# Local attention: finer steps in the order of the instructions, and new orders in every stage

### What is the reference?

```python
def attn_layer(x, Wqkv, qs, ksc, Wo):           # 16 heads of 64, window 32, six times
    q, k, v = split(x @ Wqkv)
    q = l2norm(q) * qs
    k = l2norm(k) * ksc
    q = q * cos * scale + rotate_half(q) * sin * scale
    k = k * cos * inv + rotate_half(k) * sin * inv
    out = local_attention(q, k, v)              # 32 queries see their window and the one before, masked softmax
    return out @ Wo
def ffn_layer(x, g, bln, W1, b1, W2, b2):
    a, gate = split(norm(x) @ W1 + b1)
    return a * gelu(gate) @ W2 + b2
for i in range(6):
    x = attn_layer(shift_tokens(x), ...) + x
    x = ffn_layer(shift_tokens(x), ...) + x
```

### What does the change do?

In local attention four glued pairs get a beat of their own for the second step: the mask's product and the scores (the mask comes first as before, and the wait for the transposed queries and keys now stands behind it), the logarithm and the exponential of the norm, the maximum and the subtraction, the sum and the reciprocal. All tables of beats have new numbers. No instruction is added or taken away, and no tile, bank or semaphore is changed.

```diff
@@ attend, on TensorE
+                yield self.beat(l, B[f"mask{u}"])
+                e.wait_ge(*(self.v_copied.of(l, 3), self.less.of(l, 0), self.hatted.of(l, 6), self.hatted.of(l, 7))[u])
+                e.matmul(bank[:, :], ident16[:, :], wmask16[:, t, :, :].rearrange("p h k -> p (h k)"), start=True, stop=False)
                 yield self.beat(l, B[f"score{u}"])
                 e.wait_ge(*self.turned.of(l, 2 * u + 1))
-                e.wait_ge(*(self.v_copied.of(l, 3), self.less.of(l, 0), self.hatted.of(l, 6), self.hatted.of(l, 7))[u])
-                e.matmul(bank[:, :], ident16[:, :], wmask16[:, t, :, :].rearrange("p h k -> p (h k)"), start=True, stop=False)
@@ part_on_scalar
                 e.activation(rn, self.ss[:, n % 2, :], ACT.Ln, bias=g.tiny[:, :]).then_inc(self.log.sem, 1)
+                yield self.beat(l, B[f"rexp{n}"])
                 e.wait_ge(*self.log.of(l, n))
@@ unit_on_vector
                 e.tensor_reduce(mx, sc, AX.X, ALU.max).then_inc(self.max.sem, 1)
+                yield self.beat(l, B[f"less{u}"])
                 e.wait_ge(*self.max.of(l, u))
@@
                 e.tensor_reduce(den, pr, AX.X, ALU.add).then_inc(self.sum.sem, 1)
+                yield self.beat(l, B[f"rsum{u}"])
                 e.wait_ge(*self.sum.of(l, u))
```

More of the change, by code:

```diff
@@ L270 @@
 DELTA_BEATS = {
[L271 to L276, removed]
+    "lag": 0.06, "x_turn": -21.33, "x_copy": -17.94, "norm": -3.49, "keys": 4.73, "gate_products": 9.09, "query": 13.54, "gates": 12.67,
+    "q": 9.02, "bias_k": 6.58, "k_sq": -6.76, "k_ss": -9.11, "k_max": 12.07, "bias_v": 7.01, "decay": -4.4, "k_norm": -1.34,
+    "k_turn": 3.66, "k_copy": -6.46, "kk": -0.32, "lt": 13.07, "mask0": -0.56, "inv0": 11.62, "mask1": 2.9, "inv_turn": 17.71,
+    "inv_copy": 14, "levels": 11.9, "level": 9.32, "low": -1.17, "low_copy": -2.6, "grow": 4.24, "grow_t": 1.83, "inv": 4.28,
+    "inv_t": -2.98, "u0": -3.88, "u0_copy": -6.5, "lu": -1.56, "qu0": -12.38, "r1": -0.35, "u1": -4.41, "mt0": -6.34, "u1_copy": 4.18,
+    "qu1": -0.42, "mt1": 2, "o": 4.42, "og": 3.34, "y": 9.49, "x1": 6.43, "norm2": 20.15,
 }
@@ L623 @@
 WINDOW_BEATS = {
[18 rows of a table removed]
[18 rows of a table added]
+    "y1": 45.24, "ln_square": 44.14, "var": 42.04, "rstd": 46.83, "ln_norm": 46.92, "up": 48.09, "gelu": 51.26, "y2": 54.98,
+    "gated0": 52.47, "gated1": 21.93, "gated2": 33.48, "down0": 50.17, "down1": 49.25, "down2": 46.74, "table": -0.45, "move": -25.86,
 }
@@ L1106 @@
 TILED_BEATS = {
[L1107 to L1110, removed]
+    "waves": 14, "magnitudes": 19.34, "lag": 2.4, "project": 8.78, "qk": 7.72, "v": 10.72, "score": 13, "max": -1.89, "exp": 11.58,
+    "factor": 16.73, "scaled": -10.88, "w_turn": 15.78, "wt": 16.03, "av": 16.62, "att": -18.13, "y": 18.77, "x1": 20.03, "norm2": 19.32,
+    "route": 22.02, "logits": -24.47, "r_exp": 1.09, "rank": 6.21, "weight": 28.42, "rw_turn": 29.14, "rwt": 28.72, "repeat": 37.05,
+    "up": 22.17, "up_step": 2.16, "silu": 1.23, "gated": 2.34, "weigh": 37.43, "down": 61.65, "x2": 46.02,
 }
@@ L1426 @@
 DIFFERENTIAL_BEATS = {
-    "lag": -2.34, "lambda": -0.4, "project": 11.57, "k": 10.47, "v": 22.01, "values": 22.23, "heads": 18.84, "head": 4.85, "max": -3.57,
-    "exp": 2.58, "ratio": 0.86, "dif": -5.71, "turn": 7.96, "at": 7.49, "av": 11.86, "o": 10.87, "rms": 15.35, "o_rms": 13.61,
-    "o_turn": 15.26, "ot": 18.1, "y": 31.89, "x1": 47.53, "first_o_turn": -5.71, "first_ot": 10.42,
+    "lag": -3.36, "lambda": -1.49, "project": 23.42, "k": 8.93, "v": 34.59, "values": 36.41, "heads": 33.31, "head": 5.93, "max": -6.7,
+    "exp": -2.01, "ratio": -2.14, "dif": -0.73, "turn": 9.73, "at": 5.44, "av": 12.42, "o": 7.86, "rms": 12.89, "o_rms": 14.39,
+    "o_turn": 29.33, "ot": 29.21, "y": 33.1, "x1": 66.24, "first_o_turn": -13.21, "first_ot": 8.17,
 }
@@ L1739 @@
 NARROW_BEATS = {
[L1740 to L1744, removed]
+    "third": -7.49, "powers": -6.31, "power_step": -10.74, "kernel": 161.35, "kernel_step": -118.61, "kernel_copy": 0.04, "lag": -0.78,
+    "norm1": -77.8, "norm2": -60.62, "affine": -14.55, "values": 36.65, "v": 25.17, "heads": 22.03, "head": 3.98, "max": -9.6,
+    "split": 4.38, "rows": 2.91, "add": -8.39, "second": 4.04, "exp": 0.48, "av": 1.58, "o_back": 2.65, "o_turn": 7.85, "o": 6.19,
+    "end": 55.41, "ot": 11.05, "wo": 9.4, "h1": 19.06, "up": 10.83, "gelu": 63.72, "down": 30.7, "x1": 58.98, "halves": 2.8,
+    "half": 10.41, "keys": 5.92, "project": -25.36, "first": -4.08, "rest": -6.97, "pieces": -0.05, "late": 39.6,
 }
@@ L2414 @@
 STATE_BEATS = {
-    "lag": 2.34, "kernel": 2.58, "weight": 0.64, "weight_step": -0.69, "w_turn": 9.07, "x_turn": 4.87, "xt": 4.64, "dft": 1.76, "fa": 9.91,
-    "idft": 11.8, "skip": 14.4, "norm2": 14.51, "affine": 18.89, "norm3": 20.89, "n_turn": 25.94, "quantise": 27.03, "step": 0.45,
-    "d_turn": 33.41, "xd": 35.42, "linear": 38.35, "x2": 36.35, "out": 41.06,
+    "lag": 1.88, "kernel": 1.64, "weight": -7.41, "weight_step": -0.66, "w_turn": 20.28, "x_turn": 7.63, "xt": 3.57, "dft": 8.14,
+    "fa": 7.08, "idft": 13.06, "skip": 10.53, "norm2": 17.96, "affine": 12.89, "norm3": 22.67, "n_turn": 27.81, "quantise": 27.38,
+    "step": 0.4, "d_turn": 29.98, "xd": 28.58, "linear": 31.81, "x2": 37.88, "out": 45.29,
 }
```

### What did one profiled run look like?

The page is one execution under the profiler, slowest core; times in us unless marked ns, Lnnn a source line. Parts: engine busy times, 40 slices in busy tenths (PEclk is TensorE's granted clock), DMA queues, the critical chain, the costliest instruction groups (busy, mean ns, idle before and its releaser), DMA issues. The chain is left out here.

```text
span 793.6 us, 19721 instructions; the slowest of 8 cores (785.3 to 793.6 us)
## 1 busy us (share of the span) xinstructions
PE 695.0 (88%) x7717; PEld 493.2 (62%) x7765; DVE 574.8 (72%) x1174; ACT 527.4 (66%) x1167; POOL 398.8 (50%) x517
## 2 busy tenths in 40 slices
PE   6878999899989898998999899668899886999973
PEld 4763677577667765775676667446666663455751
DVE  3558996898799679969996997245489448687165
ACT  3325877787778678777877788459388458576632
POOL 2606874585568457836864675069440097212000
PEclk9798999999999999999999999877999597799997
DMA  7402010114014110501050110030200010500000
GB/s 226 151 14 69 2 49 2 48 43 149 1 49 121 70 43 7 189 3 47 2 189 2 48 50 2 5 103 2 87 1 2 0 57 17 116 18 7 8 2 13
DMA packets 19405, 39.91 MB, mean 50 GB/s; under 512 B 6888, under 2 KB 13032, under 8 KB 17136
## 3 DMA queue, kind: packets, MB, share of 16 engines
q1 hardware_dynamic: 19312, 38.64, 16.8%
HBM read 24.21 MB, written 0.26 MB: 31 GB/s over the span
## 5 line engine op out<-in xcount | busy, mean ns | idle before, releaser
L1026 POOL TENSOR_TENSOR wb_work<-wb_work,wb_tab 128x256 f32<-128x256 f32 x192 | 163.1, 873 | 49.1 <-DVE wb_work L952 48.4
L773 PE MATMUL bank<-wb_w_qkv,wb_ysh 128*128 128x512 f32 x192 | 100.8, 613 | 3.7 <-DVE wb_ysh L1096 3.6
L1031 POOL TENSOR_TENSOR wb_work<-wb_work 128x512 f32<-128x512 f32 x48 | 61.2, 1274 | 49.4 <-DVE wb_work L960 47.6
L1037 POOL TENSOR_TENSOR wb_pr<-wb_pr,wb_den 128x512 f32<-128x512 f32 x48 | 54.2, 1130 | 54.4 <-DVE wb_den L982 54.4
L952 DVE SCALAR_TENSOR_TENSOR wb_work<-wb_rn,bank 128x512 f32<-128x512 f32 x96 | 65.5, 682 | 11.1 <-ACT wb_rn L878 10.5
L946 DVE TENSOR_REDUCE wb_ss<-wb_work 128x8 f32<-128x512 f32 x96 | 64.5, 677 | 11.1 <-ACT wb_work L872 11.1
L960 DVE TENSOR_TENSOR wb_work<-wb_work,wb_tab 128x512 f32<-128x512 f32 x96 | 72.3, 753 | 0.4
L807 PE MATMUL bank<-wb_kt,wb_qt 64*32 64x64 f32 x3072 | 53.5, 219 | 21.6 <-ACT wb_kt L886 12.7
L872 ACT ACTIVATE wb_work<-bank 128x512 f32<-128x512 f32 x96 | 56.3, 593 | 22.8 <-PE bank L773 22.0
L909 ACT ACTIVATE wb_pt<-bank 64x512 f32<-64x512 f32 x96 | 56.7, 591 | 14.4 <-PE bank L815 13.5
L779 PE MATMUL bank<-ident,wb_work 128*128 128x128 f32 x384 | 61.3, 283 | 3.1 <-DVE wb_work L965 3.0
(11 more groups left out here) (461 smaller groups left out, 1682.0 us busy)
## 6 DMA issues: line engine op xcount, KB each, us to landing
wb_w_qkv<-in_L_ffn_Wqkv SPq DMA_DIRECT2D x6, 1536.0 KB, 9.4
wb_vs<-wb_v SPq DMA_DIRECT2D x12, 768.0 KB, 5.2
wb_w_o<-in_wb_wo SPq DMA_DIRECT2D x6, 512.0 KB, 9.8
sk_operands<-sk_PQ SPq DMA_DIRECT2D x4, 512.0 KB, 7.4
wb_w<-in_L_ffn_W SPq DMA_DIRECT2D x6, 341.0 KB, 10.0
wb_vs<-wb_v SPq DMA_DIRECT2D x12, 128.0 KB, 5.6
wb_w<-in_wb_w SPq DMA_DIRECT2D x6, 192.0 KB, 10.0
nh_k_heads<-nh_k SPq DMA_DIRECT2D x56, 16.0 KB, 1.8
```

Of the source, the lines that this page charges most:

```text
L773: e.matmul(self.B[n % 2][:, :], self.ysh[:, 128 * t:128 * t + 128], w.w_qkv[:, l % 2, f:f + 512], start=True, stop=True).then_inc(self.qk. ...
L1026: a = e.tensor_tensor(rb[:, :, o:o + 32], hat[:, :, s:s + 32], tab[:, l % 2, 2 * j + 1, t:t + 1, o:o + 32].to_broadcast([128, 8, 32]), ALU ...
L1031: e.tensor_tensor(ra, ra, rb, ALU.add).then_inc(self.rotated[0].sem, 1)
```

### How long did it take before?

| what | value |
|---|---|
| time, median of 3 | 798.28 us (795.15 to 799.32) |
| profiled execution | 795.42 us, span 793.6 us (cores 785.3 to 793.6) |
| TensorE busy | 695.0 us, 88% of the span |
| VectorE busy | 574.8 us, 72% |
| ScalarE busy | 527.4 us, 66% |
| GpSimd busy | 398.8 us, 50% |
| local attention | from 59 us to 513 us of the span |

### What was expected?

TensorE was taken to set the pace of local attention, and chains of dependent work that of the other stages. The sum was 798.3 - 2.2 (filled waits) - 2 (key wait) - 1 (other stages) = 793 us, range 781 to 804.

### Did it help?

The edit saved 0.99% of the run time.

The changed kernel takes 789.69 us (787.56 to 790.55, 4 runs) against 798.8 us of the kernel before in the same comparison: a ratio of 0.9901, 95% interval 0.9876 to 0.9925 (the two medians divided give 0.9886, inside the interval). On the mean of the eight cores the profiled spans fell from 789.0 to 783.3 us, the slowest core's from 793.6 to 787.6 us. In some runs of the experiments further down the cores of one half of the chip had a lower clock than the others; such runs are left out of the ratios, and so the experiments are told by ratios and by stage times, not by medians.

What follows compares the result with a forecast made beforehand.

Steps and rivals of the forecast that it cites:

- 4.2 of its 5.2 us: Local attention: 2.2 us of idle waits filled by mask products plus 2 us of key wait; 1 us from other stages.
- TensorE sets the pace of local attention: Six local attention layers: TensorE busy 46.75 to 46.97 of 50 us, so order wins at most some 28 us.
- The wait of the scores for the copied keys: Local attention: masks fill about 8 of 11 idle waits, 0.27 us each, 2.2 us; order brings 2 us more.
- the 12.7 us of the forecast: Local attention: TensorE's largest single wait, score products waiting for the copy of the keys, 12.7 us in 11 waits.
- Most of the splits are empty: Local attention: most split second halves come directly behind their first halves; three of four masks really move.
- The short stages are set by their chains: Stages outside local attention: chains of dependent work set the time, which an order hardly shortens; 1 us gained.
- A mask placed early can hold up what is queued behind it: Local attention: mask waits for its bank, 0.3 us in each of 36, plus longer short-stage chains: about 808 us; slower 0.23.

### Why was the prediction right or wrong?

I forecast 793 us with a range of 781 to 804; 789.69 us were measured, ratio 0.9901. The direction and the range held, but the sum was made of the wrong parts: 4.2 of its 5.2 us were to come from local attention, which alone gave nothing that could be measured. That the sum came near the result is luck.

The main cause of the measured outcome is TensorE's clock outside local attention, not local attention. On the mean of the eight cores the time at half clock fell from 98.7 to 86.2 us, in differential attention from 22.8 to 13.6 and in the delta rule from 9.8 to 2.6, and these two stages became 3.8 and 1.9 us shorter, the kernel 5.7. With the old table of differential attention put back into the changed kernel the ratio to the kernel before rose from 0.9901 to 0.9957: about half of the gain hangs on that table alone. The clock shows its own price where the same order ran with either: in differential attention of the changed kernel 63.1 us with 10.2 us at half clock, 66.2 us with 20.5 and 68.4 us with 26.8. That is about 0.3 us for each us at half clock, and 12.5 us less of it make some 4 of the 5.7 us (an estimate, since the price was read in one stage). Another 1 us in differential attention is the order's own: at the same 20.5 us of half clock it took 67.0 us with the old table and 66.0 with the new one.

- *TensorE sets the pace of local attention, so an order can win at most the few per cent that it is idle.* The size held. The stage went from 456.3 to 455.4 us. With its new code and table alone the kernel took 0.9998 of the time before. But the 0.9 us did not come out of the idle time: on the core where it can be compared TensorE was idle for 25.0 us before and 26.9 after, and busy for 431.1 and 427.9 us with the same products. The busy time is no fixed floor.
- *The wait of the scores for the copied keys can be filled with 2.2 us of mask products, and the new order brings 2 us more.* This missed. The wait did shrink, from 8.8 to 1.7 us on a core whose trace has the mask's products in both kernels (the 12.7 us of the forecast come from a trace that lacks them), but the idle time as a whole didn't: transposes now wait for GpSimd and VectorE, and the next layer's projection for the residual. Taking the split back out of the changed kernel cost 3.8 us on the mean of four cores, with next to no more waiting (on one of them 2.4 us for the keys in place of 1.7) and TensorE busy for longer (4.9 us on that core); putting it alone into the old order cost 13.6 us. What the split is worth is not the width of a product times the waits it can fill; it hangs on what stands behind the mask.
- *Most of the splits are empty.* Right: three of the four pairs stayed together every time, 192 of 192.
- *The short stages are set by their chains, so the order brings 1 us there.* This is the step that failed: together they brought 4.8 us. It left out that TensorE's clock is low in them, though the rows that I read showed it (0.77 in the 50 us from 500 on, 0.88 in the last 44), and that an order can move the moment at which it falls. Moving one division on VectorE ahead of one small group in differential attention, and nothing else, made the stage 2.6 us shorter on the mean of the cores and the kernel 0.9962 of its time: on three cores the clock fell some 7 us later. The short waits for that division don't bring the fall: with all of the stage's new numbers and nothing else they were gone on all eight cores, and on seven the clock fell as early as before. They may still stand against a late one, which none of 32 cores with the old order had. In 32 traces with the new numbers the moment of the fall goes with where the stage starts against the clock's last rise: 52.3 to 52.5 us into the stage where that rise lay 2.08 to 2.29 us ahead of it, 45.2 to 45.5 us where it lay 2.34 to 2.60 us ahead. Tiled attention and the mixture went the other way, by 1.4 and 1.1 us; the state-space stage became 0.6 us shorter on every core at somewhat more half clock (12.3 us against 11.2), so that part is the order's.
- *A mask placed early can hold up what is queued behind it, some 808 us.* (0.3 us for each of 36 masks are 10.8 us, so that sum comes to 809.) It didn't happen in the changed kernel, whose table keeps the mask of unit 1 behind other work. It is what happened with the split in the old order: 1.0169 of the time before, with 17.6 us of new waits behind one mask per layer and stream.

The Trainium skill, page "TensorE: Matmul & The Clock Gate", Part 1, states that the array's clock is gated between 1.2 and 2.4 GHz by how busy the engine has been lately, and that the throttled state is the default. The traces agree on the two levels, a granted clock of 0.50 or 1.00. On the engine's work they show no plain rule: with the same order the clock fell behind a stretch of 6 us with 5.46 busy on one core and held behind one with 5.51, and through the next with 5.02, on another.

### What carries over to other kernels?

Read the granted clock stage by stage before pricing a new order. Where a stage runs at full clock with TensorE at 94%, an order moves waits about; where the clock falls in the middle of a stage, a change that moves the fall by 7 us is worth 3 us here, more than the 1 us of waits that the order itself takes away. Don't take the wait ahead of a fall for its cause: look whether the fall stays when the wait is gone.

An instruction that is split off and placed early brings its own wait along. Ask what its buffer waits for and who stands behind it in the same queue, not only what gap it fills. And compare waits only between traces that record the same instructions: here a wait of 2.4 us read as 6.3 on a core whose trace lacks the products ahead of it.

Test the parts of a change of many numbers one by one, and on every core: with the time being that of the slowest of eight, a gain on some of the cores shows late.

### What did the runs show of the hardware?

The same program in the same execution gets different clocks on different cores. In the delta rule of the changed kernel five cores spent no time at half clock (four of them took 49.2 to 49.7 us) and one spent 13.7 us and took 54.6. Over all runs 15 of 32 cores with the new table of that stage never fell to the half clock in it, and none of 40 with the old one. In differential attention the time at half clock came in steps: 10.2, 12.7 to 13.2, 20.5, 22.8 to 23.9 and 26.8 us, and none between. The Trainium skill, page "TensorE: Matmul & The Clock Gate", Part 1, states that the window in which the engine's activity is watched runs freely and isn't reset when a kernel starts, so that the same kernel comes out with different numbers of slow products. The steps, the spread over the cores, and the fall at 52.3 to 52.5 us with the last rise 2.08 to 2.29 us ahead of the stage against 45.2 to 45.5 us with it 2.34 to 2.60 us ahead (differential attention, new table) agree with that. No run here set the phase, so that it is the cause isn't shown.

A stage with unchanged code and order varied from 456.3 to 458.0 us on the mean of the cores from one kernel to the next (local attention of the kernel before, and behind other tables). That is more than the 0.9 us which the changed one gained in it.
